# The running state of a causal linear attention: the addition of the old state moved from TensorE to VectorE

**Trace summary.** One profiled execution on the slowest core, in us unless ns is written; L12 is line 12 of the kernel. 1 busy time (PEld: TensorE's weight loads), 2 busy tenths in 40 slices (PEclk: granted clock), 3 DMA queues, 4 the chain that ended last, 5 costly groups with the idle time before them and its releaser, 6 DMA issues.

```text
span 389.4 us, 8183 instructions
## 1 busy us (share of the span) xinstructions
PE 317.6 (82%) x2281; PEld 283.6 (73%) x2281; DVE 219.5 (56%) x808; ACT 147.7 (38%) x435; POOL 241.0 (62%) x237
## 2 busy tenths in 40 slices
PE   2546999999787999998854799998896899898770
PEld 2445989998676888877743687887785799798760
DVE  6771783222192898975684658888749522521213
ACT  2462565443323323223651333232256354343320
POOL 3216677777786777782228386868664477777730
PEclk9999999999968999999975889999999999999985
DMA  7627787776661322223038423232335586976605
GB/s 211 132 108 207 209 257 249 208 218 187 194 228 60 101 69 85 76 85 90 20 130 287 134 67 89 64 90 66 103 108 168 185 238 189 314 209 189 192 33 162
DMA packets 44201, 58.52 MB, mean 150 GB/s; under 512 B 6776, under 2 KB 38016, under 8 KB 44160
## 3 DMA queue, kind: packets, MB, share of 16 engines
q1 hardware_dynamic: 36832, 41.22, 36.2%
q0 software_dynamic: 5888, 12.07, 9.9%
q10 hardware_dynamic: 1440, 4.72, 3.3%
HBM read 46.58 MB, written 11.40 MB: 149 GB/s over the span
## 4 chain that ended last, share of the span: by engine, by line
PE 39%; POOL 20%; DVE 15%; DMA 13%; issue 7%; ACT 4%; SPq 1%; ACTq 0%; POOLq 0%; DVEq 0%
PE bank L576 14%; PE bank L604 9%; POOL xs L439 7%; POOL kv L470 7%; PE bank L636 6%; DMA xs<-rows_scr,row_from 6%; POOL y_scr L447 6%; DMA y_scr<-y_sb,row_i 2%; DMA back<-y_scr 2%; PE bank L588 2%; DVE at_lane L1006 2%; PE bank L521 2%; PE bank L532 2%; DVE hid L1032 2%; DMA consts_sb<-consts 1%
## 5 line engine op out<-in xcount | busy, mean ns | idle before, releaser
L576 PE MATMUL bank<-xs_t,w_up 128*128 128x128 f32 x1104 | 150.6, 288 | 9.5 <-DVE hid L1032 5.5
L576 PEld LDWEIGHTS bank<-xs_t,w_up 128*128 128x128 f32 x1104 | 140.1, 202 | 17.5 <-DVE hid L1032 6.6
L447 POOL DMA_INDIRECT y_scr<-y_sb,row_i x92 | 91.3, 993 | 53.3 <-ACT y_sb L779 34.7
L439 POOL DMA_INDIRECT xs<-rows_scr,row_from x92 | 89.8, 976 | 48.0 <-issue 22.4
L1032 DVE TENSOR_TENSOR hid<-silu,bank 128x384 f32<-128x384 f32 x92 | 50.7, 551 | 93.4 <-PE bank L576 88.6
L604 PE MATMUL bank<-w_sb,hid 128*128 x552 | 82.1, 287 | 3.9 <-DVE own L1107 1.8
L604 PEld LDWEIGHTS bank<-w_sb,hid 128*128 128x128 f32 x552 | 72.0, 199 | 7.4 <-issue 5.8
L767 ACT ACTIVATE silu<-bank 128x384 f32<-128x384 f32 x92 | 45.1, 490 | 59.9 <-PE bank L576 56.8
L775 ACT ACTIVATE xs_t<-bank 128x128 f32<-128x128 f32 x92 | 25.3, 276 | 48.9 <-PE bank L588 48.8
L636 PE MATMUL bank<-kv,consts_sb 128*128 128x288 f32 x128 | 38.0, 420 | 3.9 <-POOL kv L470 3.6
L779 ACT ACTIVATE y_sb<-bank 128x128 f32<-128x128 f32 x92 | 25.5, 277 | 41.1 <-PE bank L604 39.8
(11 more groups left out here) (103 smaller groups left out, 295.6 us busy)
## 6 DMA issues: line engine op xcount, KB each, us to landing
w_up<-in_L_ffn_w_dram SPq DMA_DIRECT2D x184, 176.0 KB
rows_scr<-rows ACTq DMA_DIRECT2D x8, 512.0 KB, 3.9
back<-y_scr SPq DMA_DIRECT2D x14, 256.0 KB, 4.0
xs<-rows_scr,row_from POOLq DMA_INDIRECT x92
y_scr<-y_sb,row_i POOLq DMA_INDIRECT x92
x_sb<-in_L_attn_x_dram SPq DMA_DIRECT2D x4, 256.0 KB, 4.3
w_sb<-in_L_ffn_w_dram SPq DMA_DIRECT2D x2, 512.0 KB, 7.0
out_dram<-x_sb SPq DMA_DIRECT2D x8, 128.0 KB, 2.5
```

The costliest lines, as they stand in the source:

```text
L439: g.indirect_dma_start(xs[:, n % RING, :], None, rows_scr[b], bass.IndirectOffsetOnAxis(ap=row_from[:, b, j:j + 1], axis=0)).then_inc(xs_i ...
L447: g.indirect_dma_start(y_scr[b], bass.IndirectOffsetOnAxis(ap=row_i[:, b, j:j + 1], axis=0), y_sb[:, b, j, :], None).then_inc(y_out[b], 16)
L576: ins = pe.matmul(up_bank[:, c * P:(c + 1) * P], w_up[:, n % W_RING, w, c * P:(c + 1) * P], xs_t[:, n % XT_RING, :], start=True, stop=True)
```

**Timings so far.**

| | before |
|---|---|
| median of 3 runs, us (lowest to highest) | 389.07 (386.22 to 389.16) |
| profiled execution, own time, us | 391.23 |
| its span, us | 389.4 |
| granted TensorE clock, mean, share of full | 0.945 |
| PE busy | 317.6 us, 82% |
| DVE (VectorE) busy | 219.5 us, 56% |
| POOL (GpSimd) busy | 241.0 us, 62% |
| ACT (ScalarE) busy | 147.7 us, 38% |

**Computes.**

```python
x = x + 0.5 * ffn(layernorm(x))
x = x + attn(layernorm(x))
x = x + 0.5 * ffn(layernorm(x))

# attn
Q, K = relu(rope(x @ wq)), relu(rope(x @ wk))
kv_state = einsum('blhd,blhm->blhdm', K, v)
kv_cumsum, k_cumsum = cumsum(kv_state, axis=1), cumsum(K, axis=1)
numerator   = einsum('blhd,blhdm->blhm', Q, kv_cumsum)
denominator = einsum('blhd,blhd->blh', Q, k_cumsum)
out = (numerator / (denominator + EPS)) @ wo
```

**Patch.** The matmul of the identity with the old state is taken out; K-transposed-times-V is masked by VectorE into a new tile `added`, and a second VectorE instruction, placed behind the reduction of the chunk, adds the old state to it.

```diff
+        added = sb("added", [P, H * VW])
@@ TensorE, half_2
                 pe.matmul(PARTS[:, 0:H * VW], qk[:, c % 2, D:2 * D],
-                          v1[:, c % 2].rearrange("p h v -> p (h v)"), start=True, stop=False)
+                          v1[:, c % 2].rearrange("p h v -> p (h v)"), start=True, stop=True)
+                pe.wait_ge(S["qt_ok"], n + 1)
                 pe.wait_ge(S["state_ok"], n + b + 1)
-                pe.matmul(PARTS[:, 0:H * VW], ident, state[:, c % 2, :], start=False, stop=True)
-                pe.wait_ge(S["qt_ok"], n + 1)
                 pe.matmul(PARTS[:, H * VW:], q_t[:, c % 2, :], state[:, c % 2, :],
                           start=True, stop=True).then_inc(S["parts_mm"], 1)
@@ VectorE, update
                 dve.wait_ge(S["parts_mm"], b * TB + c + 1)
-                v.tensor_tensor(state[:, (c + 1) % 2, :], PARTS[:, 0:H * VW], c_["own_head"],
-                                ALU.mult).then_inc(S["state_ok"], 1)
+                v.tensor_tensor(added[:, :], PARTS[:, 0:H * VW], c_["own_head"], ALU.mult).then_inc(S["added_ok"], 1)
@@ VectorE, divide, behind update, the reduction, and half_var
+                dve.wait_ge(S["added_ok"], n + 1)
+                dve.wait_ge(S["state_ok"], n + b + 1)
+                v.tensor_tensor(state[:, (c + 1) % 2, :], state[:, c % 2, :], added[:, :], ALU.add).then_inc(S["state_ok"], 1)
                 if c >= 1:
                     dve.wait_ge(S["own_x"], n)
                     tile_stats(b, FFN_2, c - 1)
```

More of the change, by code:

```diff
@@ L327, in macaron @@
             y_ok ysb_ok qkv_ok roped_ok v_ok qk_ok q_tr qt_ok kv_ok sums_mm
-            times_ok parts_mm den_ok past_ok state_ok attn_ok attn_tr attnt_ok proj_ok x_ok own_v own_x summed_ok out_st v_ones minus_ok""".split()
+            times_ok parts_mm added_ok den_ok past_ok state_ok attn_ok attn_tr attnt_ok proj_ok x_ok own_v own_x summed_ok out_st v_ones minus_ok""".split()
         S = {n: sem(n) for n in names}
```

**Predicted.** A loop through GpSimd, TensorE and VectorE was taken to bound the kernel; gain and cost of 0.24 us cancel except in two first chunks, 2 x -0.24, about -0.5 us. Forecast 388.7 us, 8 times in 10 between 386.5 and 391.0.

**After the run.** Slower: a run takes 2.8% more time than it did.

| | before | after |
|---|---|---|
| median, us (lowest to highest, 6 runs each) | 388.94 (386.22 to 389.17) | 399.14 (398.05 to 400.64) |
| ratio to before, 95% interval | | 1.0283 (1.0244 to 1.0322) |
| span of the profiled execution, us | 389.4 | 398.6 |
| granted TensorE clock | 0.945 | 0.949 |
| DVE busy, us | 219.5 | 238.2 |

A forecast was written before the change was run, and what follows sets the result against it.

The forecast's parts named there:

- a loop through GpSimd's k*v, TensorE's pieces and VectorE's list: Where the change acts, no single engine bounds: k*v starts TensorE's pieces, these free VectorE's update, its by_cos releases GpSimd.
- VectorE's wait of 0.3 us before the update: In the six middle chunks VectorE waits for TensorE's last product; this can take in all 0.24 us of the identity product.
- gain and addition cancelling: In a middle chunk -0.24 us on TensorE and +0.24 on VectorE give about nothing; in the last chunk they cancel too.
- 0.24 us would be won in each first chunk: In each sequence's first chunk the chain runs on TensorE alone, so removing the identity product wins 0.24 us there.
- the addition stands on the loop: The 128x144 addition stands behind the reduction, ahead of den, attn and by_cos, so its estimated 0.24 us is on the loop.
- the price of the new addition: VectorE's addition of 128x144, priced from own (0.21 us on the chain for 128 columns), scaled to 144 columns: 0.24 us.
- The strongest way to the other side: VectorE's addition lasts longer or TensorE's gain is lost; 0.24 us or more stay on each of 14 chunks: 392.5 us.

**Why the prediction was wrong.**

The main cause of the measured outcome: the new addition reads both of its sources from SBUF while GpSimd computes k*v, also from SBUF, and VectorE is held until k*v has ended. At the median the addition took 1.57 us where it takes 0.30 unhindered, and the kernel took 399.14 us in place of 388.94. With one of the two sources read from PSUM, and nothing else changed in place or size, it took 0.29 us in all sixteen chunks and the kernel 389.34 us beside 389.41 of the kernel before. With the addition moved to a place where no k*v runs, it took 0.30 us and the kernel 387.46 us beside 389.41. With the identity matmul kept and only such an addition put in, the kernel took 401.82 us; the ratio to before was 1.0286, that of the change 1.0283.

The Trainium skill, page "SBUF — State Buffer", section "Who interferes with whom", says that a VectorE instruction with two SBUF inputs contends with a GpSimd instruction that reads SBUF, that the later one is blocked until the first has finished, and that instructions with at most one SBUF input do not contend outside VectorE's 2-port modes. The runs here agree: 1.57 us for two SBUF sources and 0.29 us for one, both beside k*v, and 1.45 us even for a ninth of the columns. The order did not show in every record: in one chunk the addition's record begins 0.05 us ahead of k*v's, and it is still the addition that is stretched, to 2.41 us. No run shows the opposite, k*v held by VectorE; it took 2.17 to 2.20 us in every chunk.

Point by point:

- That the kernel is bound, where the change acts, by a loop through GpSimd's k*v, TensorE's pieces and VectorE's list: right. The whole loss appeared between the first and the eighth k*v of the two sequences: 10.04 us, against 10.2 in the medians and 9.2 in the spans of the two profiled executions.
- That VectorE's wait of 0.3 us before the update could take in the identity product's 0.24 us: right. With the PSUM source the masking ahead of the addition starts as soon as the residual is done, and the kernel's time comes out as before, 389.34 against 389.41 us, as gain and addition cancelling would have it.
- That 0.24 us would be won in each first chunk (the forecast of 388.7 us; the sum written down gives 388.6): not seen in the change, where the held addition covers it. With the PSUM source the way from the second to the third k*v was 6.62 and 6.34 us in place of 6.77 and 6.83, so something of the kind may be there; the medians don't resolve it.
- That the addition stands on the loop because by_cos comes behind it: right, and it made the error dear.
- The step that failed is the price of the new addition, "scaled to 144 columns this is an estimate of 0.24 us", the same whatever GpSimd does. It was taken from an instruction, own, that reads one source from PSUM and isn't held: beside the k*v of 135.80 to 137.98 us before, it took 0.28. The cost in the unhindered last chunk, 0.21 us on the chain, shows that the size was right for an idle GpSimd; beside k*v it was 1.27 us more at the median (1.57 - 0.30).
- The strongest way to the other side, VectorE's addition longer than priced, named the right place but charged at least 0.24 us on each of 14 chunks and gave 392.5 us. It gave no mechanism, and so no size.

Why 1.27 us more in an addition became 0.95 in the period of a chunk: before, k*v started every 6.44 us on average between the third and the eighth of the first sequence ((168.00 - 135.80) / 5); after, every 7.39 us between the fourth and the eighth ((173.52 - 143.97) / 4). Before, a k*v set off TensorE's pieces and VectorE's update, and by_cos from there released the k*v after the next, so the loop ran over two chunks. The trace before shows one turn of it, 12.93 us from k*v to k*v (DVE is VectorE, POOL GpSimd, PE TensorE):

```profile
135.80 2.18 POOL L470 TENSOR_TENSOR kv<-qk,v 128x1152 f32<-128x1152 f32 x1
...
142.13 0.31 DVE L1084 TENSOR_TENSOR state<-bank,consts_sb 128x144 f32<-128x144 f32 x1 [0.31 <-PE bank L660]
...
145.54 0.72 POOL L460 TENSOR_TENSOR roped<-by_cos,by_sin 128x256 f32<-128x256 f32 x1 [1.21 <-DVE by_cos L1066]
...
148.73 2.18 POOL L470 TENSOR_TENSOR kv<-qk,v 128x1152 f32<-128x1152 f32 x1
```

After, the loop is short and closes on itself in one chunk: k*v ends, the held addition ends 0.2 us later, VectorE goes down its list to by_cos, and GpSimd, 2.02 us after the end of its own k*v, starts the rotary sum (0.72), the scatter (0.16 idle, 1.01), the gather (0.30 idle, 0.96) and the next k*v (2.19). That adds up to 7.36 us. With the addition cut to 16 columns it ended 0.13 us earlier, and k*v came every 7.26 us, 0.13 less. No wait for TensorE stands in this loop, so taking work off TensorE won nothing here: with and without the identity product the stretch from first to eighth k*v is 51.9 us.

The trace before held the warning. The instruction attn also reads two SBUF tiles (own and inv_den). It normally takes 0.29 us, but twice it began while a k*v had 0.33 and 0.40 us to go. Both cases, in the timeline of the kernel before:

```profile
135.80 2.18 POOL L470 TENSOR_TENSOR kv<-qk,v 128x1152 f32<-128x1152 f32 x1
...
137.65 0.49 DVE L1114 TENSOR_TENSOR attn<-own,inv_den 128x128 f32<-128x128 f32 x1
...
238.12 2.18 POOL L470 TENSOR_TENSOR kv<-qk,v 128x1152 f32<-128x1152 f32 x1
...
239.90 0.56 DVE L1114 TENSOR_TENSOR attn<-own,inv_den 128x128 f32<-128x128 f32 x1
```

Each ends 0.16 us behind its k*v (137.98 and 138.14; 240.30 and 240.46). The group's mean, 322 ns, hid them; its longest, 557 against a median of 292, would have shown them. In four more chunks attn began 0.11 to 0.15 us before the end of k*v and took 0.29 to 0.31 us. With the addition out of the way the hold reached attn in full: 1.62 us once in the kernel with the PSUM source, 1.72 us in two chunks of the one with the addition moved.

What stayed open: GpSimd was only seen to hold VectorE with k*v, which reads and writes SBUF; the two were not tried apart. Whether its shorter rotary sum would do so wasn't tried. Beside the issue of a scatter an addition of two SBUF tiles took 0.30 us as usual.

**What to carry to other kernels.**

Price a VectorE instruction from one that reads its sources from the same memories, and look at what GpSimd does at that time: with two SBUF sources beside a 2.2 us product on GpSimd, 0.3 us of addition became 1.6. Here one source left in PSUM, or another place in the list, took the cost away; the place in VectorE's idle time beside the scatter even made the kernel 0.5% faster than before (387.46 against 389.41 us; 0.1 to 0.8% by the 95% interval). Look then at the next instruction of this kind, which may move into the same hold. In a trace, compare the least, the median and the longest of a group before its mean is used.

**What the runs showed of the hardware that had not been expected.**

- The hold is on the whole instruction and not a slowdown by element: 16 columns took 1.45 us at the median and 144 columns 1.57, and the held ones ended 0.03 to 0.05 and 0.17 to 0.19 us behind k*v.
- The recorded start doesn't tell who is held. In the second sequence the addition's record begins 0.05 us ahead of that of k*v, and it is still the addition that is stretched, to 2.41 us, while k*v keeps its 2.18:

```profile
237.35 2.41 DVE L1100 TENSOR_TENSOR state<-state,added 128x144 f32<-128x144 f32 x1
237.40 2.18 POOL L471 TENSOR_TENSOR kv<-qk,v 128x1152 f32<-128x1152 f32 x1
```

- A reduction of one SBUF source isn't held: 1.34 us both before and after, beside k*v. But one source is no safeguard by itself, as the kernel before shows too. The tensor_scalar that adds a constant to 4 columns (var_eps) reads one SBUF tile and takes 0.17 us at the median. In the kernel before it began beside the eighth k*v of both sequences, took 0.78 and 0.74, and ended 0.04 us behind k*v the first time; after the change it took 1.46 and 1.31. No run tells what sets it apart from the reduction. The first of them, and its view, both before:

```profile
168.00 2.20 POOL L470 TENSOR_TENSOR kv<-qk,v 128x1152 f32<-128x1152 f32 x1
...
169.46 0.78 DVE L898 TENSOR_SCALAR var_eps<-mean_var 128x4 f32<-128x4 f32 x1
```

```profile
L898 DVE TENSOR_SCALAR var_eps<-mean_var x12: 169/170/780, 4.8 to 285.1; 128x4 f32<-128x4 f32 x12
```

- In none of these traces did k*v itself become longer.
